# Band matrices of a per-token convolution: laid out by VectorE from a turned store, in place of TensorE transposes

## The edit

The store writes, for each sequence position in the pair and each tap, a line with all 32 units side by side, so that what is loaded has input tokens on partitions already: `band[p, q, unit]`. It takes ten DMAs a chunk (two halves of the partitions, five taps) in place of two, each with pieces of 32 units x 4 bytes. The load takes two DMAs a chunk in place of four, with 64 x 32 elements in one piece for each partition. VectorE then copies, for each head, its four units out of `band` (64 positions 32 elements apart, four adjacent units) to `ar` in the order that the convolution reads. The two transposes, their PSUM bank and the semaphore `at_mm` are gone; waits on it become waits on `ar_ev`. The weights `wk5` are kept with taps outside of units.

```diff
--- before.py
+++ after.py
@@ -26,8 +26,9 @@
 VECS = 53
 
 UNITS = TILES * CONV_HEADS
-ROW = P + TAPS - 1
-BAND = SEQ * (ROW + 1) + SEQ
+LINE = SEQ * UNITS
+SEQ_ROWS = SEQ + TAPS - 1
+BAND = P * 2192
 
 
 def audio_tower(nc, x_t, w_proj, w_ff, w_gen, w_qkv_t, w_o_t, up, down, vecs, perm, *outs):
@@ -40,7 +41,7 @@
     vals_s = nc.dram_tensor("vals_s", [CH, P, PAIRS * N], F32, kind="Internal").ap()
     h2_s = [nc.dram_tensor(f"h2_s{c}", [D, N], F32, kind="Internal").ap() for c in range(CH)]
     stat_s = nc.dram_tensor("stat_s", [2 * CH, 2, N], F32, kind="Internal").ap()
-    band_s = nc.dram_tensor("band_s", [CH, UNITS * BAND], F32, kind="Internal").ap()
+    band_s = nc.dram_tensor("band_s", [CH, BAND], F32, kind="Internal").ap()
 
     ctx = ExitStack()
     with ctx:
@@ -75,7 +76,7 @@
         mx5 = place("mx5", [P, UNITS], F32, CONST + 5120)
         su5 = place("su5", [P, UNITS], F32, CONST + 5248)
         lg5 = place("lg5", [P, UNITS, TAPS], F32, CONST + 5376)
-        wk5 = place("wk5", [P, UNITS, TAPS], F32, CONST + 6016)
+        wk5 = place("wk5", [P, TAPS, UNITS], F32, CONST + 6016)
         rstd4 = place("rstd4", [P, TILES], F32, CONST + 6656)
 
         stage = place("stage", [P, 4, N], F32, STAGE)
@@ -96,11 +97,11 @@
         xa_l = place("xa_l", [P, KB, N], F32R, E + 16 * KIB)
         xs = place("xs", [P, KB, N], F32, R2)
         ho = place("ho", [P, KB, N], F32, R2 + 16 * KIB)
-        zero = place("zero", [P, UNITS * BAND // P], F32, R2 + 48 * KIB)
+        zero = place("zero", [P, BAND // P], F32, R2 + 48 * KIB)
         mean_t = place("mean_t", [P, N], F32, E + 52 * KIB)
 
         db0 = place("db0", [P, KB, N], F32, R2 + 32 * KIB)
-        band0 = place("band0", [P, UNITS // 2, P], F32, R2 + 48 * KIB)
+        band0 = place("band0", [P, SEQ, UNITS], F32, R2 + 48 * KIB)
 
         wf_h = place("wf_h", [P, KB, D], F32R, R2)
         wf_l = place("wf_l", [P, KB, D], F32R, R2 + 32 * KIB)
@@ -111,7 +112,7 @@
         cv_l = place("cv_l", [P, KB, N], F32R, R1 + 48 * KIB)
         yt = place("yt", [P, 2, N], F32, E)
         ar = place("ar", [P, 2, N // 2], F32, E + 8 * KIB)
-        band = place("band", [P, UNITS // 2, P], F32, E + 16 * KIB)
+        band = place("band", [P, SEQ, UNITS], F32, E + 16 * KIB)
         yr_h = place("yr_h", [P, 2, N], F32R, E + 32 * KIB)
         yr_l = place("yr_l", [P, 2, N], F32R, E + 36 * KIB)
         lg = place("lg", [2 * LOGITS, N], F32, E + 40 * KIB)
@@ -184,9 +185,8 @@
         xh_sc, y_scaled, y_b, yr_hi, yr_lo, yr_used, lg_ev, lgt_mm = (
             sem(s) for s in ("xh_sc", "y_scaled", "y_b", "yr_hi", "yr_lo", "yr_used", "lg_ev", "lgt_mm"))
         sm5, exp5, skewed = (sem(s) for s in ("sm5", "exp5", "skewed"))
-        band_ld = [[sem(f"band_ld{n}{i}") for i in range(2)] for n in range(2)]
-        yt_mm, at_mm, yt_ev, ar_ev = (
-            sem(s) for s in ("yt_mm", "at_mm", "yt_ev", "ar_ev"))
+        band_ld = [sem(f"band_ld{n}") for n in range(2)]
+        yt_mm, yt_ev, ar_ev = sem("yt_mm"), sem("yt_ev"), sem("ar_ev")
         cv_mm, cv_hi, cv_lo, ff_mm, ff_ev, ff_add = (
             sem(s) for s in ("cv_mm", "cv_hi", "cv_lo", "ff_mm", "ff_ev", "ff_add"))
         res_ld = [sem(f"res_ld{i}") for i in range(2)]
@@ -513,27 +513,26 @@
                 sp.wait_ge(sm5, n * 8 + 8)
                 sp.wait_ge(band_zeroed, 16 * min(n + 2, CH))
                 for s in range(2):
-                    dst = band_s[n].rearrange("(u n) -> u n", u=UNITS)[:, s * SEQ:s * SEQ + SEQ * (ROW + 1)]
-                    dst = dst.rearrange("u (q n) -> q u n", q=SEQ)[:, :, 0:TAPS]
-                    sp.dma_start(dst, wk5[s * SEQ:(s + 1) * SEQ, :, :]).then_inc(skewed, 16)
+                    for tap in range(TAPS):
+                        at = (s * SEQ_ROWS + tap) * LINE
+                        dst = band_s[n][at:at + SEQ * (LINE + UNITS)].rearrange("(q n) -> q n", q=SEQ)[:, 0:UNITS]
+                        sp.dma_start(dst, wk5[s * SEQ:(s + 1) * SEQ, tap, :]).then_inc(skewed, 16)
 
             def band_load(n):
 
-                sp.wait_ge(skewed, 32 * (n + 1))
+                sp.wait_ge(skewed, 160 * (n + 1))
                 if n == 0:
                     sp.wait_ge(band_zeroed, 16 * CH)
                 elif n == 1:
                     sp.wait_ge(a_mm, CH * KB)
                 else:
-                    sp.wait_ge(at_mm, n * KB)
-                src = band_s[n].rearrange("(u n) -> u n", u=UNITS)[:, TAPS - 1:TAPS - 1 + SEQ * ROW]
-                src = src.rearrange("(m a) (q n) -> a q m n", a=2, q=SEQ)[:, :, :, 0:P]
+                    sp.wait_ge(ar_ev, n * KB)
                 dst = band0 if n == 0 else band
-                for i in range(2):
-                    part = slice(i * UNITS // 4, (i + 1) * UNITS // 4)
-                    for a in range(2):
-                        sp.dma_start(dst[a * SEQ:(a + 1) * SEQ, part, :], src[a][:, part, :])\
-                          .then_inc(band_ld[n % 2][i], 16)
+                for s in range(2):
+                    at = (s * SEQ_ROWS + TAPS - 1) * LINE
+                    sp.dma_start(dst[s * SEQ:(s + 1) * SEQ, :, :],
+                                 band_s[n][at:at + SEQ * LINE].rearrange("(r n) -> r n", r=SEQ))\
+                      .then_inc(band_ld[n % 2], 16)
 
             for c in range(CH):
                 if c + 1 < CH:
@@ -729,7 +728,7 @@
                 if u < U_FF + 4:
                     g.wait_ge(yt_mm, 2 * (u - U_FF) + 2)
                 elif u == U_FF + 4:
-                    g.wait_ge(at_mm, 8)
+                    g.wait_ge(ar_ev, 8)
                 unit_lo(g, u)
 
             def b_add(c, m):
@@ -1219,7 +1218,7 @@
                     v.tensor_copy(tiled, turned).then_inc(sm5, 1)
 
             def gates_softmax(n):
-                since(v, skewed, n - 1, 32, 32)
+                since(v, skewed, n - 1, 160, 160)
                 per = [P, UNITS, TAPS]
                 tiled = lg5[:, :, :].rearrange("p (h t) k -> p t h k", t=TILES)
                 since(v, sm5, n, 8, 1)
@@ -1235,10 +1234,11 @@
                 v.tensor_reduce(su5[:, :], lg5[:, :, :], AX.X, ALU.add).then_inc(sm5, 1)
                 since(v, sm5, n, 8, 5)
                 v.reciprocal(su5[:, :], su5[:, :]).then_inc(sm5, 1)
-                v.tensor_tensor(wk5[:, :, :], lg5[:, :, :], valid[:, :].unsqueeze(1).to_broadcast(per),
+                turned_wk = wk5[:, :, :].rearrange("p k u -> p u k")
+                v.tensor_tensor(turned_wk, lg5[:, :, :], valid[:, :].unsqueeze(1).to_broadcast(per),
                                 ALU.mult).then_inc(sm5, 1)
                 since(v, sm5, n, 8, 7)
-                v.tensor_tensor(wk5[:, :, :], wk5[:, :, :], su5[:, :].unsqueeze(2).to_broadcast(per),
+                v.tensor_tensor(turned_wk, turned_wk, su5[:, :].unsqueeze(2).to_broadcast(per),
                                 ALU.mult).then_inc(sm5, 1)
 
             def a_stats(n):
@@ -1259,10 +1259,15 @@
                         a_low(c + 1, k)
             y_prep(0)
 
-            def band_evac(n, h):
-                since(v, at_mm, n, 8, h + 1)
+            def band_turn(n, h):
+                if h == 0:
+                    v.wait_ge(band_ld[n % 2], 32 * (n // 2 + 1))
+                if n == 0 and h == 0:
+                    v.wait_ge(a_mm, 8 * CH)
                 since(v, cv_mm, n, 8, h - 1)
-                v.tensor_copy(ar[:, h % 2, :], bank[AT_BANK][:, 0:N // 2]).then_inc(ar_ev, 1)
+                b = band0 if n == 0 else band
+                v.tensor_copy(ar[:, h % 2, :].rearrange("p (t q) -> p t q", q=SEQ),
+                              b[:, :, h * TILES:(h + 1) * TILES].rearrange("p q t -> p t q")).then_inc(ar_ev, 1)
 
             def conv_low(n, h):
                 for s in range(2):
@@ -1273,7 +1278,7 @@
 
             for h in range(CONV_HEADS + 1):
                 if h < CONV_HEADS:
-                    band_evac(0, h)
+                    band_turn(0, h)
                 if h > 0:
                     conv_low(0, h - 1)
 
@@ -1295,7 +1300,7 @@
                     y_prep(2, lambda: gates_copy(CH - 1))
                 for h in range(CONV_HEADS + 1):
                     if h < CONV_HEADS:
-                        band_evac(c + 1, h)
+                        band_turn(c + 1, h)
                     if h > 0:
                         conv_low(c + 1, h - 1)
                 if c == 1:
@@ -1583,21 +1588,11 @@
                         pe.wait_ge(ff_ev, 8 * (n - 1) + YT_BANKS[h] + 1)
                 else:
                     pe.wait_ge(yt_ev, 8 * n + h - 1)
-                y, b = db[n], band0 if n == 0 else band
+                y = db[n]
                 for t in range(TILES):
                     mm = pe.transpose(bank[YT_BANKS[h % 2]][:, t * P:(t + 1) * P], y[:, h, t * P:(t + 1) * P],
                                       ident[:, :])
                 mm.then_inc(yt_mm, 1)
-                if h % 4 == 0:
-                    pe.wait_ge(band_ld[n % 2][h // 4], 32 * (n // 2 + 1))
```

(10 more changed lines are left out.)

## The computation

```python
h = xf @ W_proj + b_proj                                  # (32, 64, 1024)
y = _layernorm(h, ln_g, ln_b)
w = softmax((y @ W_wgen + b_wgen).reshape(B, 64, 8, 5))   # 5 taps for each token and head
yp = jnp.pad(y, ((0, 0), (4, 0), (0, 0)))
taps = jnp.stack([yp[:, k:k + 64] for k in range(5)]).reshape(5, B, 64, 8, 128)
conv = jnp.einsum('kbthr,bthk->bthr', taps, w).reshape(B, 64, 1024)
out = h + jax.nn.relu(conv @ W_ff + b_ff)
```

## The kernel as it stood

| | |
|---|---|
| median of 3 runs | 993.81 us |
| the profiled execution, its own time | 990.98 us |
| its span in the profile | 989.3 us |
| TensorE matmul busy | 960.5 us (97%) |
| VectorE busy | 505.4 us (51%) |
| ScalarE busy | 427.0 us (43%) |
| GpSimd busy | 400.6 us (40%) |
| TensorE's share of the chain that ended last | 90% |
| DMA packets, bytes | 74920, 122.89 MB |
| of them under 512 B | 29143 |

### Profiler output for the unedited kernel

How to read it: one execution, slowest core, us unless ns; L and a number is a source line. 1 busy time by engine, 2 the same in 40 slices (tenths; PEclk the granted TensorE clock), 3 DMA queues, 4 the chain that set the end, 5 groups by cost and what they waited for, 6 DMA issues and landing times.

```text
span 989.3 us, 15764 instructions
## 1 busy us (share of the span) xinstructions
PE 960.5 (97%) x6132; PEld 716.9 (72%) x6132; DVE 505.4 (51%) x841; ACT 427.0 (43%) x756; POOL 400.6 (40%) x324
## 2 busy tenths in 40 slices
PE   8999999979999899999999999999999999999996
PEld 7878787867877788788778878878887877533331
DVE  6253535568356411356366156256064568759451
ACT  6244454563543553446353243244132232467553
POOL 1225252534541122734460551451023288668632
PEclk9999999998999999999999999999999999999998
DMA  8642729294254154139002101200123966724521
GB/s 280 243 173 4 215 4 235 4 222 130 97 199 121 65 111 175 61 101 348 42 12 59 60 11 33 85 12 22 49 73 137 302 260 232 258 93 125 177 75 65
DMA packets 74920, 122.89 MB, mean 124 GB/s; under 512 B 29143, under 2 KB 38359, under 8 KB 70878
## 3 DMA queue, kind: packets, MB, share of 16 engines
q1 hardware_dynamic: 68686, 104.93, 35.1%
q0 software_dynamic: 5120, 16.78, 5.0%
q10 hardware_dynamic: 1040, 0.16, 0.1%
HBM read 79.36 MB, written 42.50 MB: 123 GB/s over the span
## 4 chain that ended last, share of the span: by engine, by line
PE 90%; DVE 4%; POOL 2%; issue 1%; ACT 1%; DMA 0%; SPq 0%; ACTq 0%; POOLq 0%; DVEq 0%
PE bank L333 23%; PE bank L334 22%; PE bank L335 22%; PE bank L1865 6%; PE bank L1874 6%; PE bank L1617 2%; PE bank L1588 1%; PE bank L1747 1%; PE bank L423 1%; PE bank L435 1%; PE bank L1774 1%; POOL vacc L369 1%; DVE db_next L1183 1%; PE bank L1561 1%; PE bank L1564 1%
## 5 line engine op out<-in xcount | busy, mean ns | idle before, releaser
L369 POOL TENSOR_TENSOR vacc<-vacc,sq 128x512 f32<-128x512 f32 x72 | 96.9, 1346 | 41.6 <-ACT sq L419 28.2
L333 PE MATMUL bank<-cv_h,wf_h 128*128 128x512 f32 x256 | 106.0, 414 | 0.0
L333 PE MATMUL bank<-xa_h,wp_h 128*128 128x512 f32 x256 | 101.9, 398 | 1.6 <-DVE xa_l L1151 1.6
L334 PE MATMUL bank<-cv_l,wf_h 128*128 128x512 f32 x256 | 100.9, 394 | 0.0
L335 PE MATMUL bank<-cv_h,wf_l 128*128 128x512 f32 x256 | 100.8, 394 | 0.0
L335 PE MATMUL bank<-xa_h,wp_l 128*128 128x512 f32 x256 | 99.8, 390 | 0.0
L334 PE MATMUL bank<-xa_l,wp_h 128*128 128x512 f32 x256 | 99.8, 390 | 0.0
L1132 ACT ACTIVATE gt<-bank 128x512 f32<-128x512 f32 x128 | 66.2, 602 | 54.0 <-PE bank L1865 54.0
L738 POOL TENSOR_TENSOR fo<-fo,res 128x512 f32<-128x512 f32 x32 | 42.4, 1339 | 111.8 <-ACT fo L884 84.3
L1865 PE MATMUL bank<-dd,up_f 64*128 64x512 f32 x256 | 65.3, 629 | 0.4 <-ACT gt L1132 0.4
L1874 PE MATMUL bank<-gt,dn_f 128*64 128x512 f32 x256 | 61.8, 604 | 0.0
(11 more groups left out here) (180 smaller groups left out, 2183.0 us busy)
## 6 DMA issues: line engine op xcount, KB each, us to landing
xs<-x_t SPq DMA_DIRECT2D x32, 256.0 KB, 6.0
h_s<-ho SPq DMA_DIRECT2D x8, 1024.0 KB, 5.0
res<-h_s SPq DMA_DIRECT2D x32, 256.0 KB, 3.5
h_s<-fo SPq DMA_DIRECT2D x32, 256.0 KB, 2.4
dc<-h_s SPq DMA_DIRECT2D x4, 2048.0 KB, 9.1
h<-h_s SPq DMA_DIRECT2D x8, 1024.0 KB, 7.8
h_s<-h SPq DMA_DIRECT2D x8, 1024.0 KB, 5.2
band_s<-zero SPq DMA_DIRECT2D x4, 1072.0 KB, 8.5
```

What stands on the lines that cost most here:

```text
L333: pe.matmul(o, wh, xh, start=start, stop=False)
L334: pe.matmul(o, wh, xl, start=False, stop=False)
L369: g.tensor_tensor(vacc[:, :], t[:, 0, :] if k == 1 else vacc[:, :], t[:, at, :], ALU.add).then_inc(ln_vac, 1)
```

## On the chip

New time over old: 0.9968, so close to no change.

The changed kernel took 988.75 us, the median of 16 runs (986.08 to 991.58); the kernel before took 991.43 us on the same chips, the median of 16 (988.37 to 996.54). The ratio is 0.9968, 95% interval 0.9955 to 0.9981: faster by 3.2 us, between 1.9 and 4.5 us. The two medians are 2.7 us apart, the two means 3.4. The forecast was 6.3 us. The profiled execution took 986.24 us, its span is 984.5 us.

The account below looks back on a forecast made before the run. The prediction took TensorE to bound the kernel where the change acts: 993.8 us less 5.3 us in the feed-forward rounds and 1.0 us in chunk 0's stage gave 987.5 us, with a range of 984.5 to 991.5 us.

Parts of the forecast that it names:

- The 24 rounds inside the feed-forward: Feed-forward stages, 24 of 32 head rounds: TensorE alone is the chain, and dropping the 0.22 us transpose pair saves 5.3 us.
- That these 5.3 us all reach the end: Whole kernel: the time saved in the feed-forward rounds was subtracted in full from the total, 5.3 us.
- Chunk 0's stage, counted as 1.0 us: Before the first feed-forward: eight transpose pairs gone, up to 1.8 us, counted 1.0 because ScalarE and VectorE are close behind.
- the 3.2 us of idle time at its end: End of the stage before the first feed-forward: unexplained idle time, expected to stay at 3.2 us.
- VectorE's copy at 0.3 to 0.6 us: Each head's strided copy, now from SBUF instead of PSUM: 0.42 us before, expected 0.3 to 0.6 us, with room in the round.
- Ten store issues a chunk in place of two on SyncE, counted as nothing: Band store: extra issues at 0.84 us each, about 7 us more SyncE time, counted as nothing since SyncE mostly waits.
- The feared end on the slow side, near 998 us: Copies over 1 us slow the rounds and extra issues delay bands and loads; slower by over 0.2% had chance 0.05.
- That the band loads should land sooner: Band load, 9.3 us over both to land before: whole 8 KB lines should land sooner, counted as nothing.

## Looking back

### Why the prediction held in direction and range, and missed the size

The forecast time was 987.5 us and the measured one is 988.75 us, but 2.4 us of that closeness are luck: the three runs that the forecast started from had a median of 993.8 us, all 16 of the kernel before have 991.4. The gain was forecast as 6.3 us and is 3.2 us, half of it.

**The main cause: TensorE no longer does the band transposes, and it is what the kernel waits for.** With as many transposes put back and all else as changed, the kernel took 1.0026 of the time before; without them 0.9968. The transposes are worth 0.58%, or 5.7 us. With the old store, old load and no transposes it took 0.9963. So the gain is TensorE's work, and none of it is the new layout's.

**The 24 rounds inside the feed-forward: right.** The prediction took 0.22 us from each, 5.3 us in all. The trace shows 5.4 us between the 3rd and the 192nd main matmul of the feed-forward, and rounds of 2.65 us in place of 2.87. The total fits better than its parts: by chunk it is 2.3, 1.4 and 1.8 us where 1.8 each was forecast, and with the old layout and no transposes 1.3, 1.4 and 1.8 us.

**That these 5.3 us all reach the end: wrong, and this is the step that failed most surely.** The prediction looked at the rounds and not at what runs beside them. During chunk 3's rounds a 2 MB load (landing in 8.2 us before, in 9.0 us now) and a GpSimd sum of 9.5 us prepare the mean of the next layer norm, which TensorE wants early in the last feed-forward step. In the kernel before that sum was ready 1.2 us before TensorE asked. The eight rounds ahead of it became 1.8 us shorter, the sum did not, and the load took 0.8 us longer, which no run explains. That is 2.6 us against a slack of 1.2, and TensorE now waits 1.6 us: 1.8 us of the lead is gone between the 192nd and the 201st matmul. Asking for that mean 2.1 us later, and nothing else, removed the wait and gave a ratio of 0.9942 to the kernel before, in place of 0.9968.

**Chunk 0's stage, counted as 1.0 us: wrong in size, and in what holds the stage.** The prediction took the 3.2 us of idle time at its end to be fixed. The traces read as TensorE out of instructions. Each has a transfer of 0.02 MB on the instruction queue ahead of the restart: before it begins at 221.4 us, and TensorE goes on at 224.25; in the changed kernel at 223.3, and TensorE goes on at 226.32. In six traces with the stop it is 2.4 to 3.0 us from the one to the other. The stop also moved in the program. Before, it fell after 24 of the last 32 convolution matmuls; with 16 transposes fewer ahead of it, it falls 16 matmuls later (8 of the convolution, 2 of a mean, 6 of the feed-forward). A shorter stop, of 0.4 to 1.1 us in four traces, lies 124 matmuls ahead of it in either kernel. The Trainium skill, in "Runtime: NRT & Kernel Launch", section "Instruction fetch mechanics", says that an engine's instruction memory is refilled in blocks of 16 KiB, by a DMA queue that the sequencer drives, and that the cost is mostly hidden. The size of the packet and the shift by a count of instructions agree with it; hidden it was not, with a stop of 3.20 us.

From 210 to 226 us the DMA engines of the changed kernel move 4.89 MB and are busy nearly all of the time, and that block comes among it. The changed kernel issues its two band loads in 1.3 us, where four took 6.8 us, so that the weight loads begin at 213.0 us and not at 217.9. Moving chunk 1's band load, 1 MB, behind the next weight loads removed the stop in the changed kernel and shortened it from 3.20 to 2.09 us in the kernel before; in both the block came 6.3 us after the block ahead of it, where it had come 8.6 and 7.1 us after it. In the three traces with the new layout and that load in its place it came 8.6 to 9.1 us after, in the two with the old layout 7.1 and 7.7. So the queued loads delay the block, in the new layout by 1 to 2 us more than in the old one. These are single traces, but the three groups do not overlap.

The clock is part of this stage too, and the prediction had no term for it. After stops of 3.20 us (before) and 4.61 us (transposes put back) TensorE ran at half its clock, each feed-forward matmul 0.43 us; after the changed kernel's 1.87 us it ran at full clock, 0.23 us each. From the end of its stop to the 3rd feed-forward matmul the kernel before took 4.85 us at half the clock; with the band load moved, and a stop of 2.09 us, it took 2.62 us at full clock. So about 2.2 of the 2.8 us by which the changed kernel's trace leads at that matmul are the clock's. Whether the other executions had it is not known.

What the stage is worth in the end is less sure. With the transposes restored and the rest of the change kept, the kernel was 2.6 us slower than before, between 1.0 and 4.2. That is the price of all that came with the change beside the transposes, and 5.7 less 2.6 gives the measured gain by construction, not as a check. Of the 5.7 us the rounds account for 5.3 less the 1.8 that were lost again; the other 2.2 us would have to be chunk 0's stage, and no trace shows them alone. Whether the 2.6 us are the new store and load or the copy that now reads SBUF stays open. With the old store and load, no transposes and a copy from SBUF the kernel was 0.5 us faster than the change, with an error of about 2 us, which speaks for the copy; the later block of instructions speaks for the layout. No run had the transposes and a copy from SBUF with the old layout.

**VectorE's copy at 0.3 to 0.6 us: right in the rounds, wrong in chunk 0's stage.** The median is 0.42 us, but there three of the eight took 1.04 to 1.50 us and a fourth 0.80, and TensorE waited 1.3 us for copies in all. The slow ones overlap GpSimd's subtraction of 1.27 us; this is VectorE's timeline in the changed kernel, then GpSimd's:

```profile
213.61 1.50 DVE L1269 COPY ar<-band 128x256 f32<-128x256 f32 x1
...
217.09 1.05 DVE L1269 COPY ar<-band 128x256 f32<-128x256 f32 x1
...
220.13 1.04 DVE L1269 COPY ar<-band 128x256 f32<-128x256 f32 x1
```

```profile
213.57 1.27 POOL L327 TENSOR_TENSOR wf_l<-stage,wf_h 128x512 fp32r<-128x512 f32 x1 [1.53 <-PE bank L1593]
216.62 1.27 POOL L327 TENSOR_TENSOR wf_l<-stage,wf_h 128x512 fp32r<-128x512 f32 x1 [1.77 <-PE bank L1593]
219.65 1.28 POOL L327 TENSOR_TENSOR wf_l<-stage,wf_h 128x512 fp32r<-128x512 f32 x1 [1.76 <-PE bank L1593]
```

Each slow copy begins while GpSimd works and ends 0.2 to 0.3 us after it does. A copy from SBUF without the stride showed the same, up to 1.39 us; the old copy, from PSUM, took 0.41 to 0.43 us beside the same subtraction. The Trainium skill, in "SBUF — State Buffer", section "Who interferes with whom", says that VectorE's two-port copies and GpSimd share a port pair that whoever issues first holds for its whole instruction, and that a VectorE instruction outside the two-port modes with at most one input in SBUF does not contend. These rows agree: GpSimd came first each time and the copy ended after it, and the old copy, which read nothing in SBUF, was not held.

**Ten store issues a chunk in place of two on SyncE, counted as nothing: right up to 200 us.** The main matmuls of the projection stage start within 0.15 us of those of before. The feared end on the slow side, near 998 us, did not come: three copies did take over 1 us, but cost TensorE little, and no matmul of the rounds waited for a band. That the band loads should land sooner was wrong: one of chunk 1's took 13.9 us to land, with twice the bytes, where one of before took 11.2 us.

What stays open is the tail. From the 65th main matmul of the output projection to the end the kernel before took 188.6 us and the changed one 189.9; the others lie between 186.9 and 189.4. No run isolated it.

### What to carry to other kernels

Work taken off a full engine is won only up to the next side chain whose slack is smaller than the sum of what was taken: look, in the rows of before, at how late the engine comes to each semaphore beyond the shortened part (here 1.2 us after a sum was ready, with 1.8 us taken ahead of it and a load 0.8 us longer), and move that use with the change. An idle stretch with no releaser at a fixed instruction is worth asking about: compare it with the instruction queue's transfers, and try to keep bulk loads that nobody needs yet out of its way (here that took the stop away, with no gain clear of the error). When a copy moves its source from PSUM to SBUF, check what GpSimd does at that time.

### What was not expected of the hardware

- TensorE stopped, as the traces read for want of instructions, for 0.9 to 4.6 us in six of the seven traces, and not at all at that place in the seventh, the changed kernel with one load of 1 MB moved. The stop sits at a place in the instruction stream and moves by as many matmuls as were removed ahead of it.
- A stop can cost more than its length. After the 3.20 us stop the kernel before ran its first feed-forward matmuls at 0.43 us each and the changed kernel, whose stop came later and was shorter, at 0.23 us, half and full rate (1.2 and 2.4 GHz); the granted clock over 225 to 250 us was 0.91 and 1.00.
- Gathering four units with a stride of 32 elements costs VectorE 0.42 us where the contiguous copy of the same 256 elements costs 0.28 us.
- Stores of 20-byte pieces against 128-byte ones, 21,121 packets fewer in all, made no difference that a matmul of the projection stage shows: all start within 0.15 us of those of before.
